# Cross-attention kernel: another order of work, other buffers and other fill engines in the prologue

**Profile.** One profiled execution on the slowest core, in us unless ns is written; L12 is line 12 of the kernel. 1 busy time (PEld: TensorE's weight loads), 2 busy tenths in 40 slices (PEclk: granted clock), 3 DMA queues, 4 the chain that ended last, 5 costly groups with the idle time before them and its releaser, 6 DMA issues. The chain is left out here.

```text
span 1263.6 us, 41424 instructions
## 1 busy us (share of the span) xinstructions
PE 1101.9 (87%) x18314; PEld 701.5 (56%) x18314; DVE 821.3 (65%) x1431; ACT 637.0 (50%) x767; POOL 525.4 (42%) x631
## 2 busy tenths in 40 slices
PE   2515999999999999999999999998674789999996
PEld 1203555555556555555655555555453657777775
DVE  7625778878787878777877878788168871111115
ACT  1301666666666666666666666665634133333331
POOL 6265556455545555554555455560078120000001
PEclk7656999999999999999999999999977879999999
DMA  6465565565556655665565566552010000000001
GB/s 223 143 206 193 167 193 170 187 186 171 186 183 199 192 178 182 180 189 184 174 186 182 185 190 191 164 162 74 4 35 0 1 1 17 18 17 17 17 17 33
DMA packets 62865, 164.24 MB, mean 130 GB/s; under 512 B 7904, under 2 KB 18784, under 8 KB 62560
## 3 DMA queue, kind: packets, MB, share of 16 engines
q1 hardware_dynamic: 62688, 161.64, 40.9%
HBM read 117.88 MB, written 43.54 MB: 128 GB/s over the span
## 5 line engine op out<-in xcount | busy, mean ns | idle before, releaser
L605 DVE TENSOR_REDUCE mx<-maxps 128x2 f32<-128x802 f32 (+1 forms) x512 | 485.9, 987 | 114.4 <-PE maxps L753 110.5
L571 ACT ACTIVATE probs<-score 128x1024 f32<-128x1024 f32 (+1 forms) x416 | 425.8, 1024 | 242.2 <-PE score L771 239.6
L788 PE MATMUL pvps<-probs,v 128*17 128x128 f32 x6656 | 263.6, 275 | 2.1 <-issue 1.3
L490 POOL CAST kparts<-kf 128x400 bf16<-128x400 f32 (+1 forms) x128 | 67.1, 524 | 341.5 <-ACT kf L544 285.7
L771 PEld LDWEIGHTS score<-qc,kst 64*128 64x128 bf16 x6656 | 123.1, 96 | 134.5 <-ACT probs L571 83.3
L771 PE MATMUL score<-qc,kst 64*128 64x64 bf16 x6656 | 171.4, 192 | 27.4 <-ACT probs L571 27.2
L753 PE MATMUL maxps<-kst,qc 64*64 64x401 bf16 (+1 forms) x2048 | 162.2, 355 | 14.5 <-DMA kst<-k_scr 7.7
L788 PEld LDWEIGHTS pvps<-probs,v 128*17 128x17 f32 x6656 | 146.4, 96 | 24.0 <-issue 3.2
L731 PE MATMUL misc<-ctxT,wk 128*128 128x400 f32 (+1 forms) x252 | 125.5, 581 | 32.3 <-ACT kf L544 19.8
L1403 DVE SCALAR_TENSOR_TENSOR acc<-ps_dn,swe,acc 128x128 f32<-128x128 f32 x128 | 36.0, 344 | 171.9 <-PE ps_dn L1441 154.3
L1337 ACT ACTIVATE hT<-ps_up 128x512 f32<-128x512 f32 x128 | 76.0, 598 | 139.1 <-PE ps_up L1452 139.0
(11 more groups left out here) (159 smaller groups left out, 699.0 us busy)
## 6 DMA issues: line engine op xcount, KB each, us to landing
kst<-k_scr SPq DMA_DIRECT2D x192, 400.2 KB, 4.2
k_scr<-kparts SPq DMA_DIRECT2D x32, 1200.8 KB, 4.9
ctxT<-in_ctxT SPq DMA_DIRECT2D x32, 800.5 KB, 7.0
kst<-in_mask SPq DMA_DIRECT2D x1, 3202.0 KB, 13.5
q_scr<-kst SPq DMA_DIRECT2D x6, 384.0 KB, 4.5
qc<-q_scr SPq DMA_DIRECT2D x6, 384.0 KB, 6.7
wup<-in_w_up SPq DMA_DIRECT2D x8, 256.0 KB, 2.7
wdn<-in_w_dn SPq DMA_DIRECT2D x8, 256.0 KB, 3.1
```

The costliest lines, as they stand in the source:

```text
L571: nc.scalar.activation(probs[tile % NPR][0:n, :], score[0:n, :, :].rearrange("k a c -> k (a c)"), ACT.Exp).then_inc(exp_done, 1)
L605: nc.vector.tensor_reduce(mx2[:, chunk, 2 * quad:2 * quad + 2], maxps[s % 2][:, :, 0:MCH[chunk][1]], AX.X, ALU.max).then_inc(max_red, 1)
L788: last = nc.tensor.matmul(pvps[32 * g:32 * g + VW, r * P:(r + 1) * P], v[p][0:n, t, pair, :], moving[:, pair, :, :], start=(t == 0 and r = ...
```

**Old kernel.**

| | before |
|---|---|
| median of 3 runs | 1267.99 us (1264.76 to 1268.93) |
| the profiled execution's own time | 1265.53 us, span 1263.6 us |
| PE, DVE, ACT, POOL busy in the span | 87%, 65%, 50%, 42% |
| PE busy, 0 to 50 us | 18.8 us |
| PE busy, 50 to 100 us | 12.6 us, granted clock 0.50 |
| PE busy, 100 to 130 us | 22.0 of 30 us, granted clock 0.66 |
| PE busy, 130 to 166, 166 to 203, 203 to 240 us | 34.8 of 36, 35.8 of 37, 36.3 of 37 us, granted clock 1.00 |
| fill of `qc` with zeros, POOL | 6.92 us, from 13.83 us |
| fill of one `kst` with ones, POOL | 5.54 us, from 20.69 us |
| sum over half of the mask, ACT | 5.53 us, from 42.27 us |

**Reference program.**

```python
def _L0_xattn_ref(query, key, value, mask, Wq, bq, Wk, bk, Wv, bv, Wo, bo):
    B, S, D, H = (2, 256, 128, 16)
    DH = D // H
    q = _split_heads(query @ Wq.T + bq)
    k = _split_heads(key @ Wk.T + bk)
    v = _split_heads(value @ Wv.T + bv)
    scores = jnp.einsum('bhqd,bhkd->bhqk', q, k) / math.sqrt(DH)
    scores = jnp.where(mask[:, None, :, :], scores, jnp.float32(1e-09))
    attn = jax.nn.softmax(scores, axis=-1)
    x = jnp.einsum('bhqk,bhkd->bhqd', attn, v)
    x = x.transpose(0, 2, 1, 3).reshape(query.shape[0], -1, H * DH)
    return x @ Wo.T + bo
...
x = x + _L0_xattn_ref(_layernorm(x, axis=-1), ctx_1024, ctx_1024, mask_BxSxS2_bf1, ...)   # x (32, 64, 128), ctx (32, 1601, 128), mask all true
x = x + _L0_attn_ref(_layernorm(x, axis=-1), ...)
x = x + _L0_ffn_ref(_layernorm(x, axis=-1), ...)
```

**Modification.**

- K of batch 0 is projected in one go into four PSUM banks, and K of batch 1 is projected, evicted and split in the prologue too; its store and reads are issued first behind the check of the mask.
- `kst[1]` is filled by ACT at the very start, `kst[0]` and the first quarter of `qc` by POOL between the two steps of the layer norm, `kst[2]` by POOL behind both splits of K. The other three quarters of `qc` are filled by POOL in the loop.
- The split of the first 512 queries lies at the start of the `v` buffer, the rest in `qc` itself, and the transposed input at the end of `v`. The rest is stored in the prologue and read back in the loop, and the late weights are loaded in the loop.
- The mask is checked in four pieces on DVE and four on ACT, between the groups of 512 queries.

```diff
-        self.q_parts = room["q_parts"]
-        self.fmin, self.fsum = sb("fmin", [P, 1], F32), sb("fsum", [P, 1], F32)
-        self.ok_a, self.ok = sb("ok_a", [P, 1], F32), sb("ok", [P, 1], F32)
+        self.q_first, self.q_rest = room["q_first"], room["q_rest"]
+        self.fmin, self.fsum = sb("fmin", [P, 4], F32), sb("fsum", [P, 4], F32)
+        self.ok_a, self.ok_b, self.ok = sb("ok_a", [P, 4], F32), sb("ok_b", [P, 4], F32), sb("ok", [P, 1], F32)
...
+        self.piece = self.half // 4
...
-                         self.q_parts[:, part, lo:hi]).then_inc(self.q_stored[0 if first else 1], 16)
-
-    def gpsimd(self, pool):
+                         self.q_first[:, part, :] if first else self.q_rest[:, part, lo:hi]).then_inc(self.q_stored[0 if first else 1], 16)
...
         for n, (t0, t1) in enumerate(((0, 4), (4, NT))):
+            meanwhile(n)
             pool.wait_ge(self.var_done, t1)
...
-        qf, parts, rest = self.room["qf"], self.q_parts, self.rest
+        qf, rest = self.room["qf"], self.rest
         for g in range(4):
             s = slice(512 * g, 512 * g + 512)
+            at = lambda part: self.q_rest[:, part, s] if g else self.q_first[:, part, :]
             dve.wait_ge(self.q_evac, g + 1)
-            nc.vector.tensor_copy(parts[:, 0, s], qf[:, s]).then_inc(self.split, 1)
+            nc.vector.tensor_copy(at(0), qf[:, s]).then_inc(self.split, 1)
             dve.wait_ge(self.split, 4 * g + 1)
-            nc.vector.tensor_tensor(rest[:, :], qf[:, s], parts[:, 0, s], ALU.subtract).then_inc(self.split, 1)
+            nc.vector.tensor_tensor(rest[:, :], qf[:, s], at(0), ALU.subtract).then_inc(self.split, 1)
             dve.wait_ge(self.split, 4 * g + 2)
-            nc.vector.tensor_copy(parts[:, 1, s], rest[:, :]).then_inc(self.split, 1)
+            nc.vector.tensor_copy(at(1), rest[:, :]).then_inc(self.split, 1)
             dve.wait_ge(self.split, 4 * g + 3)
-            nc.vector.tensor_tensor(parts[:, 2, s], rest[:, :], parts[:, 1, s], ALU.subtract).then_inc(self.split, 1)
+            nc.vector.tensor_tensor(at(2), rest[:, :], at(1), ALU.subtract).then_inc(self.split, 1)
+            if g == 0:
+                dve.wait_ge(self.mask_in, 16)
+            nc.vector.tensor_reduce(self.fmin[:, g:g + 1], self.room["mask"][:, g * self.piece:(g + 1) * self.piece],
+                                    AX.X, ALU.min).then_inc(self.fmin_done, 1)
...
-        dve.wait_ge(self.fmin_done, 1)
-        dve.wait_ge(self.fsum_done, 1)
+        dve.wait_ge(self.fmin_done, 4)
+        dve.wait_ge(self.fsum_done, 4)
         nc.vector.tensor_scalar(self.ok_a[:, :], self.fmin[:, :], 257.0, None, ALU.is_equal).then_inc(self.ok_done, 1)
         dve.wait_ge(self.ok_done, 1)
-        nc.vector.scalar_tensor_tensor(out=self.ok[:, :], in0=self.fsum[:, :], scalar=257.0 * (self.n16 - self.half),
+        nc.vector.scalar_tensor_tensor(out=self.ok_b[:, :], in0=self.fsum[:, :], scalar=257.0 * self.piece,
                                        in1=self.ok_a[:, :], op0=ALU.is_equal, op1=ALU.mult).then_inc(self.ok_done, 1)
+        dve.wait_ge(self.ok_done, 2)
+        nc.vector.tensor_reduce(self.ok[:, :], self.ok_b[:, :], AX.X, ALU.min).then_inc(self.ok_done, 1)
...
+    def scalar(self, act, g):
         nc, ps_t, ps_q = self.nc, self.room["ps_t"], self.room["ps_q"]
-        act.wait_ge(self.bqs_done, 1)
-        for g in range(4):
-            act.wait_ge(self.tr_done, g + 1)
-            nc.scalar.activation(self.room["xnT"][:, 512 * g:512 * g + 512], ps_t[g % 2], ACT.Copy)\
-                .then_inc(self.tr_evac, 1)
-            act.wait_ge(self.q_done, g + 1)
-            nc.scalar.activation(self.room["qf"][:, 512 * g:512 * g + 512], ps_q[g % 2], ACT.Identity,
-                                 bias=self.bqs[:, 0:1], scale=DH ** -0.5).then_inc(self.q_evac, 1)
...
+    def sum_mask(self, act, g):
         nc = self.nc
-        act.wait_ge(self.mask_in, 16)
-
-        words = self.room["mask"][:, self.half:self.n16]
-        nc.scalar.activation(words.bitcast(BF16), words, ACT.Copy, accum_out=self.fsum[:, :]).then_inc(self.fsum_done, 1)
+        if g == 0:
+            act.wait_ge(self.mask_in, 16)
+
+        words = self.room["mask"][:, self.half + g * self.piece:self.half + (g + 1) * self.piece]
+        nc.scalar.activation(words.bitcast(BF16), words, ACT.Copy, accum_out=self.fsum[:, g:g + 1])\
+            .then_inc(self.fsum_done, 1)
...
-PRIMED = (("k", 0), ("k", 1), ("k", 2), ("k", 3), ("v", 0), ("v", 1))
+PRIMED = (("k", 0, 0), ("k", 0, 1), ("k", 0, 2), ("k", 0, 3), ("v", 0, 0), ("v", 0, 1),
+          ("k", 1, 0), ("k", 1, 1), ("k", 1, 2), ("k", 1, 3))
...
-        v = [sb(f"v{i}", [P, KT, NPAIR, VW], F32) for i in range(2)]
+        VN = KT * NPAIR * VW
+        v_flat = sb("v", [P, 2 * VN], F32)
+        v = [v_flat[:, i * VN:(i + 1) * VN].rearrange("k (t p c) -> k t p c", p=NPAIR, c=VW) for i in range(2)]
+        two_ones = sb("two_ones", [P, 1], F32)
...
-        q_parts = kst_flat[1][:, 4096:4096 + 3 * TOK].rearrange("p (s n) -> p s n", s=3)
+        q_first = v_flat[:, 0:768].bitcast(BF16).rearrange("p (s n) -> p s n", s=3)
...
-            "mask": kst_flat[2][:, :].bitcast(U16), "xn": probs4, "xnT": args2, "qf": att, "q_parts": q_parts,
+            "mask": kst_flat[2][:, :].bitcast(U16), "xn": probs4, "xnT": v_flat[:, 2 * VN - TOK:2 * VN], "qf": att, "q_first": q_first, "q_rest": qc,
...
+        k_banks = [misc, pvps, score[:, 1, :], score[:, 0, :],
+                   pvps, score[:, 1, :], maxps[1][:, 0, :], maxps[1][:, 1, :]]
...
+                sp.wait_ge(qc_zero, 1 if first else 2)
...
-            def later():
-
-                query.store_q(sp, False)
-                load_qc(False)
+            def load_late():
+
                 for name, shape, to_all in LATE_WEIGHTS:
                     src = drams[name].to_broadcast([P, shape[1]]) if to_all else drams[name]
                     sp.dma_start(w[name][:, :], src).then_inc(late_in, 16)
@@ -418,17 +435,23 @@
             load_ctx(1, 1)
             load_ctx(2, 2)
             query.store_q(sp, True)
-            sp.wait_ge(qc_zero, 1)
             load_qc(True)
-            sp.wait_ge(ones_in, 1)
+            sp.wait_ge(ones_in[0], 1)
             write_k(0, True)
             read_k(0, 0)
+            query.store_q(sp, False)
             with sp.If(query.all_true(sp)):
-                later()
+                write_k(1, False)
+                sp.wait_ge(ones_in[1], 1)
+                read_k(1, 1)
                 for pos in range(FIRST, LAST):
+                    if pos == KT + 1:
+                        load_qc(False)
+                    if pos == 3 * KT + 1:
+                        load_late()
                     for off, what in LOADS.items():
                         b = batch_at(pos, off)
-                        if b is None or (b == 0 and what != "m_rows") or (what == "ctx" and b < NB3):
+                        if b is None or (b < 2 and what in ("k_write", "k_read")) or (what == "ctx" and b < NB3):
...
-                pool.memset(kst_flat[n][:, :].bitcast(F32), TWO_ONES).then_inc(ones_in, 1)
-                pool.wait_ge(ones_in, n + 1)
+                pool.memset(kst_flat[n][:, :].bitcast(F32), TWO_ONES).then_inc(ones_in[n], 1)
...
-            pool.memset(qe[:, :, :].rearrange("m p q -> m (p q)").bitcast(F32), 0.0)
-            pool.memset(mzero[:, :, :].rearrange("m p q -> m (p q)").bitcast(F32), 0.0)
-            query.gpsimd(pool)
-            pool.memset(qc[:, :, :].rearrange("m p q -> m (p q)").bitcast(F32), 0.0).then_inc(qc_zero, 1)
-            ones(0)
-            for j in range(NCH):
-                split_k(0, j, True)
-            pool.wait_ge(query.fmin_done, 1)
-            pool.wait_ge(query.fsum_done, 1)
-            pool.wait_ge(query.q_stored[1], NSLOT * 16)
-            ones(1)
+            def meanwhile(n):
+
+                if n == 0:
+                    ones(0)
+                else:
+                    pool.memset(qc[:, :, 0:512], 0.0).then_inc(qc_zero, 1)
+
+            pool.memset(two_ones[:, :], TWO_ONES).then_inc(two_done, 1)
+            query.gpsimd(pool, meanwhile)
+            for b in range(2):
+                for j in range(NCH):
+                    split_k(b, j, b == 0)
+            pool.wait_ge(query.fmin_done, 4)
+            pool.wait_ge(query.fsum_done, 4)
             ones(2)
             with pool.If(query.all_true(pool)):
                 for pos in range(FIRST, LAST):
                     item = misc_at(pos)
                     if item and item[0] == "k":
                         split_k(item[1], item[2], False)
+                        if item == ("k", 2, NCH - 1):
+                            pool.wait_ge(query.q_stored[1], NSLOT * 16)
+                            pool.memset(qc[:, :, 512:TOK], 0.0).then_inc(qc_zero, 1)
...
+            act.wait_ge(two_done, 1)
```

(114 more changed lines are left out.)

**Estimate beforehand.** PE is busy nearly all the time from 130 us, so only the first score tile's time can move: 85 instead of 124 us, at most 1 us lost in the loop, 39 us less, 1268 to 1229 us, between 1221 and 1242.

**After the run.** The kernel now needs 2.6% less time.

The changed kernel takes 1234.4 us (median of 5, 1232.68 to 1242.4) against 1267.99 us: the ratio is 0.9742, 95% interval 0.9708 to 0.9776. Timed once more on another occasion it was 1238.29 us against 1266.99, ratio 0.9784 (0.9747 to 0.9821). So the change gives 29 to 34 us. The profiled execution of after took 1242.4 us (span 1240.5), the slowest of its five, so its trace shows 23 us of the gain.

The account below looks back on a forecast made before the run.

Parts of the forecast that it names:

- The layer norm on DVE, 9 us foreseen: Start of the new chain in the prologue: all twelve late tiles take 9 us, from 14.3 to about 23.5 us.
- four of the twelve tiles ran beside the fills until 27.9 us: DVE's layer norm before: four late tiles beside POOL's fills ended at about 27.9 us, the other eight in 5.9 us.
- The K split of batch 1 foreseen to begin at 45.5 us and its store at 60: Prologue: split starts at 45.5 us, takes 14.4 us to its store, at about 60 instead of 99.26.
- 25.0 us taken over from before: From the store of K of batch 1 to the first score tile: 25.0 us stay, giving 85 instead of 124.
- The maxima of batch 0, foreseen as done by 72 us: Before the first score tile: K of batch 0 in place by about 54 us, its maxima done by about 72.
- at most 1 us for the loop: In the loop: POOL's fill of three quarters of the query buffer, some 10 us, costs at most 1 us.
- the rival that would undo the whole gain: Late fill and query reads delay K splits and reads of batches 3 and 4, starving PE: 1272 us; slower given 0.02.
- batch of 37 us: In the loop: POOL has more than the fill's some 10 us idle in each batch of 37 us.
- The sum, 39 us: Whole kernel: 39 us less, from 1268 to 1229 us.

**Why the prediction was right, and the term that it missed.**

The kernel became 29 to 34 us faster because K of batch 1 reaches its buffer earlier. Before, POOL waited 25.05 us for the queries to be stored out of a K buffer and then filled two buffers for 11.13 us before it split that K; afterwards nothing of this stands ahead of the split, and the first score tile comes at 88.7 instead of 124.2 us. With this wait and the two fills on POOL put back alone (and ACT's fill of one of these buffers gone), the tile came 18.9 us later than that and the kernel took 1257.2 us instead of 1234.4 and 1238.3 (its two timings): 19 to 23 us, the largest single part. How much of it the late store makes, and how much the fills, was not separated: before, SyncE issued the store only at 64.47 us, though the split queries were ready at 43.6 us, and issuing it earlier without any other change was not tried.

- **What bounds the kernel.** The prediction took the loop as full and the time of the first score tile as all that the change can move. For the gain that was right: with the fills put back, the tile moved by 19 to 20 us and the whole by 19 to 23 us. But the change also moved the loop itself, as below.
- **The layer norm on DVE, 9 us foreseen.** It took 10.3 instead of 19.8 us. The reason given, POOL's fills beside it, was right, but its rows were misread. It said that four of the twelve tiles ran beside the fills until 27.9 us. A view of the kernel before that ends at 20 us shows two, the second of them held until 26.38, just behind the end of the fills at 26.23:

```profile
13.92 12.46 DVE L143 TENSOR_SCALAR probs<-x_sb,mv,rstd 128x128 f32<-128x128 f32 x2 [1.48 <-POOL rstd L125]
```

With the fills put back beside the norm (17.3 us for the twelve tiles, kernel 1244.4 us) it was the same: the operation that DVE had begun did not go slowly, it ended with the fills. The Trainium skill, SBUF — State Buffer, section "Who interferes with whom", says that VectorE in a two-port mode and GpSimd take a shared pair of ports for a whole instruction and that the other "fully blocks". The traces agree in the length, 5.59 us for a DVE operation of 128x4 elements beside a fill of 5.54 us; in which mode DVE ran, no trace shows.

- **The K split of batch 1 foreseen to begin at 45.5 us and its store at 60.** They came at 47.8 and 61.4.
- **From that store to the first score tile, 25.0 us taken over from before.** It was 27.3 us (88.71 - 61.39). The difference lies in the transfers: from the store to the first of the reads 6.3 us against 4.9 before, and from there to the maxima 16.1 against 15.1. What made them longer was not tried. The maxima of batch 0, foreseen as done by 72 us, ran on to 79.7, and PE then waited only 1.09 us for the K of batch 1: two chains now end within about 1 us, so more work on the K of batch 1 alone should soon meet the other chain (an argument, not a run).
- **The term that was mis-sized: at most 1 us for the loop.** This is the step of the prediction that failed. It looked at POOL's late fill of the query buffer, and took the six reads of the queries behind it only as the rival that would undo the whole gain. From the first row of maxima to the last the changed kernel gave back 11.7 us, and 9.3 us in its second profile. The largest part is one stall: the six reads and a context load keep the DMA engines full while the small row of maxima is sent; PE waits 4.7 us for it and then runs at half clock for 5 us. The step between rows of maxima took 31.8 us against 25.3 before, 6.5 us given back, and 29.1 to 33.0 us in every profile with the reads at that place. With the six reads spread over six batches that step was 26.3 us, though the whole did not get measurably shorter (1236.9 against 1238.3 us).
- **The late fill and POOL's idle time.** The fill took 10.34 us, as foreseen, and PE waited at most 0.9 us at a time from the first score tile to 133 us, so it hurt little. But the "batch of 37 us" in which it was to fit is misread: a batch takes 24.8 us, and POOL is busy for 13.1 of them. The fill just fits into the 11.7 us that are left.
- **The sum, 39 us.** Of these, 35.5 came at the first score tile, and 33.6 and 28.7 in the two timings. The rest of what is given back in the profiled execution, 5 us in sum, is 8.5 us in the steps of batches 5, 12 and 31, less 3.3 us that the others gain. The granted clock was 0.93 to 0.94 in those three, against 1.00 in an undisturbed step, and in the last two PE waited 1.5 and 1.7 us for a K read. What started them stays open; in the second profile of the changed kernel these three steps were 1.7 to 2.2 us shorter, so how much they give back differs from one execution to another.
- **The other parts of the change.** Projecting K of batch 1 ahead of the branch is worth little by itself: with it back in the loop the kernel took 1244.7 us and the first score tile came 4.7 us later. Most of even that goes back to POOL's last fill, which fell onto DVE's mask check. The parts do not add up singly, as each edit also shifts which of POOL's operations run beside DVE: the three that were put back one by one moved the tile by 18.9, 5.9 and 4.7 us, 29.5 of 35.5. How much ACT's fill is worth against another early place on POOL was not tried.

**What to carry to other kernels.**

When a loop is full, follow the chain to its first tile and ask what every buffer in it is borrowed for: a borrowed K buffer cost a store, a fill and all that queued behind them. Put POOL's fills where DVE waits or where it does nothing that they block, and look out for very small DVE operations beside them. When engines wait for a store, look also at when it was issued. When work is moved out of the prologue into the loop, look not at its busy time but at the small transfer that is issued right behind it.

**What the runs showed of the hardware.**

- A fill on POOL can hold a DVE operation for its whole length: 5.59 us for 128x4 elements that otherwise take 0.17 us, and 9.04 us for two 128x128 tiles beside two fills of 3.51 and 5.54 us. DVE's work out of PSUM was not held: beside the fill of 10.34 us its maxima took 0.9 to 1.0 us each and a copy 0.69 us, as elsewhere. Beside POOL's splits, twelve such tiles took 10.3 us, 0.86 each; four with no split or fill beside them took 1.15 us, 0.29 each.
- A fill costs by elements, not bytes: 128x4096 in bf16 took 3.51 us and 128x6528 in f32 5.54 us, 0.86 and 0.85 ns for an element of a row. So the whole query buffer takes 3.51 + 10.34 = 13.85 us as bf16, and 6.92 us as f32 before. The Trainium skill, VectorE: DVE Perf Modes, section "Zero memsets can be issued as uint32 (trn2)", says of VectorE's memset that it takes a cycle per element whatever the type. Here it is POOL on which the type makes no difference.
- A transfer of 6 KB issued behind reads of 2.3 MB and a load of 800 KB was seen by PE after 9.7 us.
- A wait of 4.7 us of PE was followed by some 5 us at a granted clock of 0.50, so that the step took 31.8 us instead of the 24.8 of an undisturbed one; in a second profile, with a wait of 4.6 us, it took 33.0.
